# The output's store moved from the sync engine to ScalarE's queue, in a pipelined two-layer graph attention kernel

### Which function is being tuned?

```python
# layer 0, adj holds 0 or 1 here
h = relu(layernorm(x))
e = leaky_relu(einsum('bid,bjd->bij', h * a_0, h), 0.2)
alpha = softmax(where(adj == 1, e, -9e15), axis=-1)
x = x + einsum('bij,bjd->bid', alpha, h)
# layer 1, four heads of 64
h = relu(layernorm(x))
hw = einsum('bnd,hde->bhne', h, W)
w = leaky_relu(src_i + dst_j, 0.01)      # from hw, a_src, a_dst
att = softmax(where(adj == 0, -1e9, w), axis=-1)
out = relu(att @ hw + bias) + hw
out = layernorm_per_head(out) * gamma + beta
x = x + out
```

### What does the change do?

The store, with the wait for VectorE's last addition into `y` (`out_ready`), leaves the sync engine's program, where it stood ahead of the sixth mask load. It enters ScalarE's program between the second and the third pair of exponentials of the pass. Its source, its destination and its signal stay the same.

```diff
@@ sync engine, one_pass
                 for j in range(R):
                     if j == 1 and more:
                         load_x(g + 1, 1 - p)
-                    if j == 5 and do2:
-                        need(sp, S["out_ready"], g - 1)
-                        sp.dma_start(out[g - 2, :, :].rearrange("(r p) d -> p r d", p=P), y[:]).then_inc(S["out_stored"], 16)
                     if more:
@@ ScalarE, one_pass
                 for i in range(R):
+                    if do2 and i == 2:
+                        need(act, S["out_ready"], g - 1)
+                        act.dma_start(out[g - 2, :, :].rearrange("(r p) d -> p r d", p=P), y[:]).then_inc(S["out_stored"], 16)
                     if do0:
                         exponents(g, i)
```

### What does the profiler show before the change?

The page is one execution under the profiler, slowest core; times in us unless marked ns, Lnnn a source line. Parts: engine busy times, 40 slices in busy tenths (PEclk is TensorE's granted clock), DMA queues, the critical chain, the costliest instruction groups (busy, mean ns, idle before and its releaser), DMA issues.

```text
span 2349.3 us, 27609 instructions
## 1 busy us (share of the span) xinstructions
PE 2023.2 (86%) x9613; PEld 1217.4 (52%) x9613; DVE 1749.8 (74%) x3346; ACT 988.0 (42%) x1265; POOL 367.7 (16%) x290
## 2 busy tenths in 40 slices
PE   4799979979799797988979799797997979989984
PEld 3656545545455454554645455454554545546531
DVE  2559768876788776777877688776887777778885
ACT  2654534534345353443525335353453434535220
POOL 2101102021120211201121011210202112011011
PEclk9899989989899898998989999898998989989997
DMA  4103020020201202012030200302002020110000
GB/s 130 55 9 90 1 81 28 27 81 2 81 27 37 72 1 90 19 48 61 1 98 10 81 28 4 105 1 81 28 27 81 1 86 23 45 54 7 12 19 19
DMA packets 168788, 102.89 MB, mean 44 GB/s; under 512 B 4799, under 2 KB 168642, under 8 KB 168642
## 3 DMA queue, kind: packets, MB, share of 16 engines
q1 hardware_dynamic: 168576, 100.94, 14.2%
q10 hardware_dynamic: 66, 0.01, 0.0%
HBM read 84.17 MB, written 16.78 MB: 43 GB/s over the span
## 4 chain that ended last, share of the span: by engine, by line
issue 39%; DVE 25%; PE 23%; DMA 6%; POOL 4%; ACT 2%; SPq 0%; DVEq 0%; POOLq 0%; ACTq 0%
DVE f_qs L1153 9%; PE f_n_ps L813 8%; PE f_e_ps L721 7%; PE f_n_ps L776 4%; DMA out<-f_y 3%; POOL f_off L1364 3%; DMA f_adj<-in_adj 2%; PE f_om_ps L755 2%; DVE f_hst L1173 2%; DVE f_y L1166 2%; DVE f_y L1170 2%; DVE f_stats L1050 1%; DVE f_ahT_pT_lo L1059 1%; DVE f_hT_hs_lo L1058 1%; DVE f_ahT_pT_hi L1090 1%
## 5 line engine op out<-in xcount | busy, mean ns | idle before, releaser
L813 PE MATMUL f_n_ps<-f_qs,f_hb 128*65 128x512 f32 x2048 | 949.1, 605 | 26.3 <-DVE f_qs L1153 21.4
L1153 DVE SCALAR_TENSOR_TENSOR f_qs<-f_ub,f_V,f_mT 128x1024 f32<-128x1024 f32 x512 | 668.8, 1323 | 9.5 <-PE f_n_ps L813 7.2
L813 PEld LDWEIGHTS f_n_ps<-f_qs,f_hb 128*65 128x65 f32 x2048 | 272.9, 140 | 500.4 <-issue 444.9
L755 PE MATMUL f_om_ps<-f_hT_hs_hi,f_ahT_pT_hi 128*128 128x258 f32 x1024 | 179.5, 322 | 196.1 <-DVE f_ahT_pT_hi L1090 188.9
L755 PEld LDWEIGHTS f_om_ps<-f_hT_hs_hi,f_ahT_pT_hi 128*128 128x128 f32 x1024 | 146.4, 206 | 239.0 <-DVE f_ahT_pT_hi L1090 195.4
L919 ACT ACTIVATE f_T<-f_e_ps 128x1024 f32<-128x1024 f32 x128 | 131.1, 1024 | 277.2 <-PE f_e_ps L727 277.2
L1065 DVE CUSTOM_DVE_ANT_0 f_T<-f_e_ps,f_T 128x1024 f32<-128x1024 f32 x128 | 156.3, 1221 | 114.3 <-issue 61.9
L721 PE MATMUL f_e_ps<-f_hT_hs_hi,f_ahT_pT_hi 128*128 128x512 f32 x512 | 236.2, 461 | 4.8 <-DVE f_ahT_pT_lo L1059 4.8
L936 ACT ACTIVATE f_ahT_pT_hi<-f_T,f_small 128x1024 fp32r<-128x1024 f32 x64 | 73.3, 1146 | 333.9 <-PE f_om_ps L755 296.4
L721 PE MATMUL f_e_ps<-f_hT_hs_lo,f_ahT_pT_hi 128*128 128x512 f32 x512 | 201.7, 394 | 0.0
L721 PE MATMUL f_e_ps<-f_hT_hs_hi,f_ahT_pT_lo 128*128 128x512 f32 x512 | 201.6, 394 | 0.0
(11 more groups left out here) (142 smaller groups left out, 2666.6 us busy)
## 6 DMA issues: line engine op xcount, KB each, us to landing
f_adj<-in_adj SPq DMA_DIRECT2D x120, 512.0 KB, 3.9
f_xs<-in_x SPq DMA_DIRECT2D x16, 1024.0 KB, 5.7
out<-f_y SPq DMA_DIRECT2D x16, 1024.0 KB, 6.3
f_qs<-in_adj SPq DMA_DIRECT2D x8, 512.0 KB, 6.0
wa<-in_L_gnn_W SPq DMA_DIRECT2D x4, 64.0 KB, 2.2
aT<-in_L_gnn_a SPq DMA_DIRECT2D x4, 1.0 KB, 2.2
attn_rows<-in_L_gnn_a_src ACTq DMA_DIRECT2D x1, 5.0 KB
attn_rows<-in_L_gnn_a_dst ACTq DMA_DIRECT2D x1, 5.0 KB
```

Source lines behind the costliest of these rows:

```text
L755: last = pe.matmul(o_ps[i % 2][:, 0:width], pT[i % 2][a][:, j, :], hs[b][:, j, 0:width], start=(a == 0 and b == 0 and j == 0), stop=(a == ...
L813: last = pe.matmul(n_ps[0:E + 1, half_, :], hb[:, j, h, :], qs[u % Q_RING][:, half_ * 512:(half_ + 1) * 512], start=(j == 0), stop=(j == R ...
L1153: dve.scalar_tensor_tensor(qs[u % Q_RING][:], ub[h], V[:, j, h:h + 1], mT[p][:, j, :], ALU.max, ALU.mult)\
```

### How fast was the old version?

| what | value |
|---|---|
| median of 3 runs | 2354.25 us (2350.44 to 2354.4) |
| profiled execution | 2351.4 us, span 2349.3 us |
| TensorE busy | 2023.2 us (86%), mean granted clock 0.942 |
| VectorE busy | 1749.8 us (74%) |
| ScalarE busy | 988.0 us (42%) |
| GpSimd busy | 367.7 us (16%) |
| store `out<-f_y` | 16 of 1024 KB, 6.3 us median to landing |
| mask load `f_adj<-in_adj` | 120 of 512 KB, 3.9 us median to landing |

### What happened to the run time?

Run time went down by 6.8%.

The kernel went from 2353.22 us (median of 4 runs) to 2191.95 us (median of 4, 2191.73 to 2192.12): ratio 0.9316, 95% interval 0.93 to 0.9332, or 161 us less. The profiled execution's span fell from 2349.3 to 2190.1 us, by 159.2 us.

The account below looks back on a forecast made before the run. VectorE's wait for the store was taken to bound the kernel where the change acts. Thirteen passes at 14.3 us give 186 us; the clock's 10 us may be eaten by new waits: 2168 us, range 2135 to 2215.

Parts of the forecast that it names:

- VectorE's wait for the store: Before the first head's multiply into `y`, in 13 passes: 215.2 us idle in all; the 16.52 us in the pass shown vanish.
- what would be left of the 16.5 us: At VectorE's shift for the next layer norm, held by GpSimd's root until about 1063.3: some 14.3 us per pass, 186 us.
- ScalarE's part: After its second pair of exponentials ScalarE would idle 4.44 us anyway, so issuing the store costs nothing that counts.
- the clock: TensorE's granted clock, 0.64 just after the stall, should stay nearer full: perhaps 10 us more gained.
- new waits: Among the now nearly equal engines, new waits may eat as much as the clock's 10 us.
- The way to the other side: ScalarE, waiting for `y`, delays third exponentials and TensorE gets less clock: nothing gained, about 2370 us; chance of slower 0.02.

### Why was the prediction right, and what it sized wrongly?

**The main cause was named rightly: VectorE's wait for the store.** In the kernel before, VectorE stood idle 215.2 us, about 16.5 us in each of 13 passes, in front of the first head's multiply into `y`, because the store of the old `y` was issued by the sync engine behind the load of `x` and four mask loads. After the change this wait is gone and the time fell by 161 us, to 2191.95 us. Three runs fix the cause. With the store left late in its old place but the first head written to a buffer of its own, so that VectorE asks 24 us later, the kernel took 2189.75 us. With the store issued early by the sync engine, ahead of the load of `x`, it took 2198.86 us. With ScalarE issuing it late, ahead of the seventh pair of exponentials, 151.9 us of the wait came back and it took 2294.04 us. (Beside these three runs the kernel before took 2358.76 us, so the first two are ratios of 0.928 and 0.9323, against 0.9316 for the change itself.) So the place counts and the engine does not. The Trainium skill, page "DMA: Bandwidth & Descriptors", section "Issuing engines are not separate DMA queues", says that transfers started by different engines run on the same 16 DMA engines and that a second issuing engine saves only issue time; the ratios agree, 0.9323 with the sync engine and 0.9316 with ScalarE.

**The step that was off: what would be left of the 16.5 us.** The prediction kept 14.3 us per pass, 186 us over 13 passes, since VectorE's shift for the next layer norm would wait 2.2 us for GpSimd's inverse root. Measured from the starts of the loads of `x`, eleven passes apart, a pass shrank from 143.18 us ((2036.58 - 461.60) / 11) to 130.69 us ((1889.86 - 452.24) / 11), so 12.5 us were kept. The term that was mis-sized is that wait: 9.2 us before, 61.6 us after, so 52.4 us or 4.0 us in each of the 13 passes instead of 2.2. The difference, 13 x 1.8 = 23 us, is nearly all of the 24 us between the forecast of 2168 us and the result.

**Why it was larger.** The prediction read the wait off one point, the moment when GpSimd is free after its fourth mask conversion behind the load of `x`, taken from a pass in which VectorE idled meanwhile. Now VectorE works through that time, and GpSimd's own work got longer: its conversions took 1303 ns in the mean instead of 1160, its busy time rose from 367.7 to 401.3 us. GpSimd computes two such roots in a pass, one for each layer's norm. From the start of the load of `x` to the end of the first root the prediction had 27.4 us (1035.79 to 1063.2); the changed kernel took 29.2 us in the mean of the 13 passes, and these 1.8 us are what was missing. The four conversions in that chain took 5.5 us together instead of 4.2 us, since some began during one of VectorE's unit products (its elementwise step in each of layer 1's 32 units), and those took about 2 us instead of 1.05. The chain was 28.1 to 28.6 us long in the seven passes where one of the four was slow, 30.7 to 31.1 us in the five where two were, and 27.25 us in the last pass. No run removed these slow conversions alone, so their part is read from the trace. VectorE itself came to the shift when forecast, 25.4 us after the start of the load against 25.35. In the 13 passes its wait for the first root was 1.5 to 5.8 us, 3.9 us in the mean, and in 11 of them the second root of the pass came 0.27 us late as well. That the wait is a property of the chain, one buffer that is loaded and converted eight times a pass, seven of them after the load of `x`, was shown by two runs: computing the first root one conversion earlier left the time at 2193.86 us, since the second root became 1.4 to 6.8 us late in twelve of the 13 passes; putting the load of `x`, which waits for VectorE, behind five mask loads instead of one took 54.5 us off the wait and the kernel to 2131.22 us.

**ScalarE's part was right.** The prediction held that issuing there costs nothing that counts, because ScalarE would idle 4.44 us at that place anyway. It did wait for `y`, 32.9 us in 14 passes, and with the store taken off ScalarE, and this wait gone, the time was the same (ratio 0.9323 against 0.9316).

**By the sum of the waits, the clock added nothing of its own.** The forecast had put 10 us on TensorE's clock, and as much against it on new waits. TensorE's granted clock rose, from 0.942 to 0.983 in the mean: before, it had been 0.77 and 0.64 in the two stretches of a pass in and after the stall, and in the two stretches of a pass around the same multiply of the changed kernel it was 1.00, the 2.4 GHz level. But VectorE's two waits for the store and the root, -215.2 + 52.4 = -162.8 us, leave nothing of the 159.2 us by which the span fell, and VectorE's longest wait for TensorE, in front of the head sums, is 114.8 us in both kernels. No run changed the clock alone, so the 10 us stay unmeasured as a term; what the runs show in their place is this sum.

**The way to the other side did not come.** It had ScalarE holding back the third exponentials and TensorE getting less clock; the former was off the path (taking its wait away gained nothing) and the latter went the other way (0.942 to 0.983).

### What carries over to other kernels?

A store that frees a buffer belongs in an instruction stream at the point where its data are ready; behind loads that wait for something else it lands late, and its reader pays. Which queue takes it is secondary: here both early places that were run, one on each engine, gave the whole gain, and a late place on ScalarE gave less than half of it. When a wait of 16.5 us goes, look for the next thing the same engine asks for and follow the chain that makes it from its start, with durations taken beside busy neighbours, because the next wait moves with the chain: reordering within this one only moved the wait, and starting it earlier removed it.

### What did the runs show of the hardware that was not expected?

GpSimd's conversion of a mask tile took about twice as long when it began during one of VectorE's unit products (`qs`, line 1153). In the changed kernel, in order of time:

```profile
867.64 1.05 POOL L1364 TENSOR_SCALAR f_off<-f_adj 128x1024 bf16<-128x1024 uint32 x1
...
884.88 1.28 DVE L1153 SCALAR_TENSOR_TENSOR f_qs<-f_ub,f_V,f_mT 128x1024 f32<-128x1024 f32 x1
885.08 1.98 POOL L1364 TENSOR_SCALAR f_off<-f_adj 128x1024 bf16<-128x1024 uint32 x1
```

The one that began 0.20 us into the product took 1.98 us; the one at 867.64, with no product beside it, 1.05. Of the changed kernel's 32 conversions over 1.5 us, 28 began inside a product. The other order slowed the product instead. In the kernel before:

```profile
1080.94 1.05 POOL L1364 TENSOR_SCALAR f_off<-f_adj 128x1024 bf16<-128x1024 uint32 x1
...
1081.13 1.93 DVE L1153 SCALAR_TENSOR_TENSOR f_qs<-f_ub,f_V,f_mT 128x1024 f32<-128x1024 f32 x1
```

Here the product began 0.19 us into the conversion and took 1.93 us, and the conversion kept its 1.05. The Trainium skill, page "SBUF — State Buffer", section "Who interferes with whom", says that a VectorE instruction with two inputs in SBUF contends with a GpSimd instruction that reads SBUF, and that the order of issue decides which of the two is blocked; these rows agree, as the product reads two SBUF tensors. No run here took the product away to test it alone, and spans on GpSimd are rough.

The 1 MB store landed in 4.5 us in the median, from either queue, where it was issued early with no load in flight, and in 6.3 us in the kernel before, where it was issued 0.6 us after a mask load.
